# First layer: own projection two tiles ahead, scores as columns of the four-head projection, fold loads in pieces

## The edit

`project0` runs two tiles ahead of `project1`, with three buffers for x (the third is the mean's). The score columns are stored between the two halves of W, so that `project1` is one product of 264 columns and one of 256, in two banks, and ScalarE copies h in two halves. Root and conversion move one tile ahead of `project1`. VectorE takes the first sum of the next tile ahead of this tile's scale. The fold's matrices are loaded in four pieces each; behind layer 2's projection one piece follows each of the last eight loads of x.

```diff
-        self.Bj, self.qj, self.rho = sb("Bj", [P, T, H]), sb("qj", [P, T, H]), sb("rho", [P, H, T])
+        self.factors = sb("factors", [P, 3, T * H])
+        self.Bj, self.qj = [self.factors[:, i, :].rearrange("p (t h) -> p t h", h=H) for i in range(2)]
+        self.rho = self.factors[:, 2, :].rearrange("p (h t) -> p h t", h=H)
...
     def load(self, sp):
+        for k in range(K):
+            self.load_src(sp, k)
+        for k in range(K):
+            self.load_comb(sp, k)
+        self.load_bias(sp)
+
+    def load_src(self, sp, k):
+        sp.dma_start(self.src[:, k, :], self.w[self.mat][k * P:(k + 1) * P, :]).then_inc(self.src_in, 16)
+
+    def load_comb(self, sp, k):
+        r0 = (self.half * K + k) * P
+        sp.dma_start(self.comb[:, k, :], self.w["L3_gnn_W_comb"][r0:r0 + P, :]).then_inc(self.comb_in, 16)
+
+    def load_bias(self, sp):
         nc = self.nc
-        sp.dma_start(self.src, self.w[self.mat].rearrange("(k p) c -> p k c", p=P)).then_inc(self.src_in, 16)
-        half = self.w["L3_gnn_W_comb"].rearrange("(k p) c -> p k c", p=P)[:, self.half * K:(self.half + 1) * K, :]
-        sp.dma_start(self.comb, half).then_inc(self.comb_in, 16)
         sp.dma_start(self.bias, self.bias_from).then_inc(self.bias_in, 16)
         with nc.allow_non_contiguous_dma("a bias vector laid over partitions"):
             sp.dma_start(self.bcol, self.w[self.vec].rearrange("(k p) -> p k", p=P)).then_inc(self.bias_in, 16)
...
-        w0, w1 = sb("w0", [P, K, D]), sb("w1", [P, K, D])
-        w1a = sb("w1a", [P, K, 2 * H])
+        w0, w1x = sb("w0", [P, K, D]), sb("w1", [P, K, D + 2 * H])
+        w1, w1a = [w1x[:, :, 0:D // 2], w1x[:, :, D // 2 + 2 * H:]], w1x[:, :, D // 2:D // 2 + 2 * H]
         nrow = shared[:, PARTS[0][1]:PARTS[0][1] + D]
-        xin = [sb(f"xin{i}", [P, D]) for i in range(2)]
+        xin = [sb(f"xin{i}", [P, D]) for i in range(2)] + [hmean[:]]
...
-        prod = hmean[:].bitcast(U8)
+        prod = F1.factors[:].rearrange("p f n -> p (f n)").bitcast(U8)
...
-        p_s, p_rho = pb("ps", [P, K, 2 * H]), pb("prho", [P, D])
+        p_h2, p_rho = pb("ph2", [P, D]), pb("prho", [P, D])
+        p_w1a = p_h2[:, 0:K * 2 * H].rearrange("p (k c) -> p k c", k=K)
...
-                if warm(t):
-                    sp.wait_ge(res_done, t - 1)
+                if t >= 3:
+                    sp.wait_ge(res_done, t - 2)
...
-            sp.dma_start(w1[:], matrix("L1_gnn_W")).then_inc(w1_in, 16)
+            for i in range(2):
+                sp.dma_start(w1[i], matrix("L1_gnn_W")[:, :, i * D // 2:(i + 1) * D // 2]).then_inc(w1_in, 16)
             features(1, 1)
+            features(2, 2)
             for t in range(1, T):
                 for k in range(NPART):
                     load_rows(t, k)
-                if exists(t + 1):
-                    features(t + 1, (t + 1) % 2)
+                if exists(t + 2):
+                    features(t + 2, (t + 2) % 3)
                 columns(t - 1, (t - 1) % 2)
...
             def project1(t):
                 pe.wait_ge(x1T_ready, t + 1)
-                if not (t == 0):
-                    pe.wait_ge(h_ready, t)
-                for k in range(K):
-                    nc.tensor.matmul(p_h[:], x1T[:, k, :], w1[:, k, :], start=(k == 0), stop=(k == K - 1))
                 if t == 0:
                     pe.wait_ge(w1a_ready, 1)
                 else:
                     pe.wait_ge(score_done, t)
-                for k in range(K):
-                    last = nc.tensor.matmul(p_s[:, 0, :], x1T[:, k, :], w1a[:, k, :], start=(k == 0), stop=(k == K - 1))
-                last.then_inc(h_done, 1)
+                    pe.wait_ge(h_ready, 2 * t)
+                for half, lo, wide in ((p_h, 0, D // 2 + 2 * H), (p_h2, D // 2 + 2 * H, D // 2)):
+                    for k in range(K):
+                        last = nc.tensor.matmul(half[:, 0:wide], x1T[:, k, :], w1x[:, k, lo:lo + wide],
+                                                start=(k == 0), stop=(k == K - 1))
+                    last.then_inc(h_done, 1)
...
             attention_columns()
+            project0(1)
+            transpose0(2, 2)
             for t in range(T):
                 transpose1(t, t % 2)
-                if exists(t + 1):
-                    project0(t + 1)
                 if exists(t + 2):
-                    transpose0(t + 2, t % 2)
+                    project0(t + 2)
+                if exists(t + 3):
+                    transpose0(t + 3, t % 3)
                 project1(t)
...
             def projected(t):
-                act.wait_ge(h_done, t + 1)
-                nc.scalar.copy(scores[:, t, 0:2 * H], p_s[:, 0, :]).then_inc(score_done, 1)
-                nc.scalar.copy(h[:, t, :, 0:d], p_h[:].rearrange("p (h d) -> p h d", d=d)).then_inc(h_ready, 1)
+                act.wait_ge(h_done, 2 * t + 1)
+                nc.scalar.copy(scores[:, t, 0:2 * H], p_h[:, D // 2:D // 2 + 2 * H]).then_inc(score_done, 1)
+                for i, bank in enumerate((p_h, p_h2)):
+                    act.wait_ge(h_done, 2 * t + 1 + i)
+                    nc.scalar.copy(h[:, t, 2 * i:2 * i + 2, 0:d],
+                                   bank[:, 0:D // 2].rearrange("p (h d) -> p h d", d=d)).then_inc(h_ready, 1)
...
-            turned1(0)
+            nc.scalar.copy(w1a.rearrange("p k (i h) -> p k h i", h=H),
+                           p_w1a.rearrange("p k (h i) -> p k h i", h=H)).then_inc(w1a_ready, 1)
             turned0(2)
-            for t in range(1, T):
-                root(t)
+            for t in range(T):
                 if exists(t + 1):
-                    convert(t + 1, (t + 1) % 2, 0)
-                projected(t - 1)
+                    root(t + 1)
+                if exists(t + 2):
+                    convert(t + 2, t % 2, 0)
+                if t > 0:
+                    projected(t - 1)
                 turned1(t)
-                if exists(t + 1):
-                    convert(t + 1, (t + 1) % 2, 1)
-                    convert(t + 1, (t + 1) % 2, 2)
                 if exists(t + 2):
-                    turned0(t + 2)
+                    convert(t + 2, t % 2, 1)
+                    convert(t + 2, t % 2, 2)
+                if exists(t + 3):
+                    turned0(t + 3)
             projected(T - 1)
...
-                nc.vector.scalar_tensor_tensor(out=res[:], in0=res[:], scalar=0.0, in1=xin[b][:],
+                nc.vector.scalar_tensor_tensor(out=res[:], in0=res[:], scalar=0.0, in1=xin[t % 3][:],
...
                 norm(t, t % 2)
+                if exists(t + 1):
+                    sums(t + 1, (t + 1) % 2, 0)
                 scale(t, t % 2)
-                if t == T - 3:
-                    nc.vector.memset(xin[1][96:P, :], 0.0).then_inc(last_pad, 1)
+                if t == T - 4:
+                    nc.vector.memset(xin[(T - 1) % 3][96:P, :], 0.0).then_inc(last_pad, 1)
                 if exists(t + 1):
-                    for k in range(NPART):
+                    for k in range(1, NPART):
                         sums(t + 1, (t + 1) % 2, k)
...
         def load(t, b):
             if warm(t):
                 sp.wait_ge(self.px_done, t - 1)
+            sp.dma_start(self.xin[b][:], self.x_t[t]).then_inc(self.x_in[b], 16)
             if t == at:
                 sp.wait_ge(self.layer1.z_ready, 2 * T)
                 sp.wait_ge(self.layer1.tile_done, T)
-                fold.load(sp)
-            sp.dma_start(self.xin[b][:], self.x_t[t]).then_inc(self.x_in[b], 16)
+                fold.load_bias(sp)
+            if at <= t < at + K:
+                fold.load_src(sp, t - at)
+            if at + K <= t < at + 2 * K:
+                fold.load_comb(sp, t - at - K)
...
-            P2.sync(sp, fold, T - 4)
+            P2.sync(sp, fold, T - 2 * K)
```

More of the change, by code:

```diff
@@ L174, in turn @@
     def turn(self, pe):
-        pe.wait_ge(self.src_in, 16)
+        pe.wait_ge(self.src_in, 16 * K)
         for k in range(K):
@@ L190, in product @@
         if f == 0:
-            pe.wait_ge(self.comb_in, 16)
+            pe.wait_ge(self.comb_in, 16 * K)
             pe.wait_ge(self.turn_read, K)
@@ L301, in layer0_block @@
         ones_set, consts, ident_chain = sem("ones_set"), sem("consts"), sem("ident_chain")
-        rows_in, x_in = [sem(f"rows_in{i}") for i in range(NPART)], [sem(f"x_in{i}") for i in range(2)]
+        rows_in, x_in = [sem(f"rows_in{i}") for i in range(NPART)], [sem(f"x_in{i}") for i in range(3)]
         wself_in, wneigh_in, w1_in, acol_in = sem("wself_in"), sem("wneigh_in"), sem("w1_in"), sem("acol_in")
@@ L400, in late @@
                 if t == 4:
-                    pool.wait_ge(h_done, 1)
+                    pool.wait_ge(h_done, 2)
                 pool.wait_ge(x1_ready, t + 1)
@@ L440, in attention_columns @@
             def attention_columns():
-                pe.wait_ge(w1_in, 16)
+                pe.wait_ge(w1_in, 32)
                 for i in range(H):
@@ L447, in attention_columns @@
```

(41 more changed lines are left out.)

## What the kernel has to compute

```python
x = layernorm(x + relu(x @ w_self.T + (adj @ x[:, 0])[:, None] * w_neigh.sum(1)))   # layer 0
h = x @ W                       # layer 1: four heads of 128
e = leaky(h @ a1 + (h @ a2).T)  # per head; masked by adj, softmax, @ h, elu
x = layernorm(x + elu(softmax(mask(e)) @ h))
x = layernorm(x + attention8(x @ W_lin.T))                                          # layer 2: eight heads of 64
self_f, nb_f = x @ W_self + b_self, (mask @ x / deg) @ W_nb + b_nb                  # layer 3
x = layernorm(x + relu(concat(self_f, nb_f) @ W_comb + b_comb))
```

## The kernel as it stood

| | |
|---|---|
| median of three runs | 2445.89 us (2442.44 to 2446.02) |
| profiled execution | 2447.59 us, span 2445.8 us |
| TensorE busy | 2394.2 us (98%) |
| VectorE busy | 1876.4 us (77%) |
| ScalarE busy | 628.5 us (26%) |
| first stage, 60 to 120 us: TensorE / VectorE / ScalarE busy | 60.00 / 52.43 / 40.54 us |
| the same stretch: granted clock, data moved | 1.00, 311 GB/s |
| 1000 to 1020 us: TensorE busy, granted clock | 17.81 us, 0.91 |

### Its profile

The page is one execution under the profiler, slowest core; times in us unless marked ns, Lnnn a source line. Parts: engine busy times, 40 slices in busy tenths (PEclk is TensorE's granted clock), DMA queues, the critical chain, the costliest instruction groups (busy, mean ns, idle before and its releaser), DMA issues.

```text
span 2445.8 us, 43004 instructions
## 1 busy us (share of the span) xinstructions
PE 2394.2 (98%) x18665; PEld 1465.7 (60%) x18665; DVE 1876.4 (77%) x2155; ACT 628.5 (26%) x1699; POOL 306.0 (13%) x286
## 2 busy tenths in 40 slices
PE   8999999999999999999999999999999999999998
PEld 5555599999999994433333333333333444588786
DVE  6888489999999999789999999999999711111322
ACT  4666510212222222070000000222210311233333
POOL 0000002334243433000000000000000210000000
PEclk9999999999999999999999999999999999999999
DMA  8999400111101113201001001121220443211221
GB/s 252 307 310 286 133 33 18 36 35 35 36 31 37 37 42 99 87 35 36 22 23 29 23 22 40 45 70 61 73 72 17 154 155 95 61 52 52 69 86 61
DMA packets 148271, 193.64 MB, mean 79 GB/s; under 512 B 83776, under 2 KB 85240, under 8 KB 147699
## 3 DMA queue, kind: packets, MB, share of 16 engines
q1 hardware_dynamic: 118099, 151.30, 20.5%
q10 hardware_dynamic: 25824, 25.96, 3.3%
q0 software_dynamic: 4160, 13.63, 1.5%
HBM read 131.65 MB, written 48.13 MB: 74 GB/s over the span
## 4 chain that ended last, share of the span: by engine, by line
PE 54%; DVE 1%; DMA 1%; issue 1%; ACT 0%; POOL 0%; ACTq 0%; SPq 0%; POOLq 0%; DVEq 0%; PEldq 0%
PE a_acc L1375 36%; PE a_acc L1430 9%; PE a_acc L1417 4%; PE a_pz L1430 3%; PE a_pz L1400 3%; DVE a_st L1310 0%; PE a_acc L1390 0%; DMA l_zres<-z 0%; DVE a_wgt L1307 0%; DMA out_dram<-l_zres 0%; DMA hbuf<-x 0%; DVE l_zres L1337 0%; DVE a_mv L1312 0%; DVE shared L1340 0%; DVE l_st L1343 0%
## 5 line engine op out<-in xcount | busy, mean ns | idle before, releaser
L1375 PE MATMUL a_acc<-a_wgt,hbuf 128*32 128x416 f32 x9984 | 874.1, 513 | 5.4 <-DVE a_wgt L1283 5.4
L1375 PEld LDWEIGHTS a_acc<-a_wgt,hbuf 128*32 128x32 f32 x9984 | 299.9, 110 | 579.6 <-issue 573.4
L1044 PE MATMUL a_acc<-hbuf,a_wgt 128*128 128x129 f32 x5408 | 615.7, 276 | 13.2 <-DVE a_wgt L1020 12.9
L1044 PEld LDWEIGHTS a_acc<-hbuf,a_wgt 128*128 128x128 f32 x5408 | 607.3, 192 | 22.4 <-DVE a_wgt L1020 22.4
L1020 DVE SCALAR_TENSOR_TENSOR a_wgt<-shared,f_qj,adjT 128x512 f32<-128x512 f32 (+1 forms) x728 | 586.6, 846 | 39.3 <-PE a_acc L1044 4.1
L1283 DVE SCALAR_TENSOR_TENSOR a_wgt<-shared,f_qj,adjT 128x1664 f32<-128x1664 f32 x208 | 400.4, 1945 | 17.6 <-PE a_acc L1375 1.5
L1283 DVE SCALAR_TENSOR_TENSOR a_wgt<-a_rho_b,f_qj,adjT 128x1664 f32<-128x1664 f32 x208 | 400.3, 1944 | 17.2 <-PE a_acc L1375 1.7
L1430 PE MATMUL a_acc<-l_parts,l_cols 128*128 128x512 f32 x1040 | 256.7, 396 | 4.6 <-DVE shared L1337 1.8
L1430 PEld LDWEIGHTS a_acc<-l_parts,l_cols 128*128 128x128 f32 x1040 | 195.5, 189 | 54.1 <-issue 4.1
L1337 DVE SCALAR_TENSOR_TENSOR l_zres<-a_acc,l_rdeg,l_zres 128x512 f32<-128x512 f32 x10 | 7.5, 751 | 212.2 <-PEq L1434 203.1
L1548 ACT CAST l_cols<-adjT 128x512 fp32r<-128x512 uint8 (+1 forms) x208 | 112.2, 541 | 207.3 <-PE a_acc L1430 108.7
(11 more groups left out here) (203 smaller groups left out, 1762.1 us busy)
## 6 DMA issues: line engine op xcount, KB each, us to landing
shared<-in_adj_dram SPq DMA_DIRECT2D x25, 556.0 KB
l_rest<-in_adj_dram SPq DMA_DIRECT2D x25, 556.0 KB
l_rest<-in_adj_dram SPq DMA_DIRECT2D x25, 551.5 KB
shared<-x SPq DMA_DIRECT2D x39, 256.0 KB, 2.7
x<-l_x POOLq DMA_DIRECT2D x26, 256.0 KB, 4.0
a_xin<-x ACTq DMA_DIRECT2D x26, 256.0 KB, 2.6
x<-a_xin ACTq DMA_DIRECT2D x26, 256.0 KB, 2.0
p_xin<-x SPq DMA_DIRECT2D x26, 256.0 KB, 2.7
```

What stands on the lines that cost most here:

```text
L1044: last = nc.tensor.matmul(bank[m][:, (i - i0) * (d + 1):(i - i0 + 1) * (d + 1)], wgt[n % W][:, i * P:(i + 1) * P], h[:, j, head, :], start ...
L1375: last = nc.tensor.matmul(acc[u % 2][k][32 * g:32 * g + 32, :].rearrange("p (t c) -> p t c", c=32), weights[k], streams[:, :, 32 * g:32 * ...
```

## On the chip

The edit hardly moved the run time (-0.30%).

The changed kernel takes 2438.27 us (median of 12 runs, 2436.34 to 2441.76) where the kernel before, over its 12 runs, takes 2446.11 us. That is 7.84 us less, a ratio of 0.9970 (95% interval 0.9962 to 0.9978). The profiled execution took 2438.51 us, with a span of 2436.7 us.

A forecast was written before the change was run, and what follows sets the result against it. The prediction took the first layer's ScalarE-VectorE loop, nearly as long as TensorE's gapless 8.59 us tile, to limit the gain. Terms of -4 (loop), +3 (stage end) and -5 us (fold loads) sum to -6 us: 2440 us, range 2431 to 2447.

The forecast's parts named there:

- The loop sets the gain, not TensorE's saving: First layer: the ScalarE-VectorE loop is nearly as long as TensorE's 8.59 us tile, so the smaller number counts, not 0.8 us.
- Its size: First layer's loop: 0.23 us wait lost, second copy of h paid for, leaving about 0.15 us a tile, 4 us over 25.
- a wait of 0.23 us: ScalarE's wait on TensorE before the score copy, the only one inside the loop, which the change was to remove.
- the second copy: ScalarE copying h as two of 256 instead of one of 512: an estimated 0.05 to 0.1 us more a tile.
- What the end gives back: End of the first stage: the four-head projection lags by a tile, so nearly one more must follow, some 3 us.
- the removal of the products and the running ahead: First layer, TensorE: eight score products, about 0.8 us a tile, leave it and its projection runs ahead; gain named jointly.
- VectorE's chain, with the sum drawn ahead of the scale, a little shorter than the loop: First layer: VectorE's own chain, with its sum taken before the scale, was put a little below the loop's tile time.
- The fold: Later, at the fold's loads: they stop blocking x, which was to gain 5 us, from stall and lowered clock.
- 4.0 us of stall: TensorE's wait for x behind the fold's loads, expected to go: 4.0 us.
- 1 us of lowered clock: TensorE behind the stall at the fold's loads: some of the lowered clock goes, about 1 us.

## Review

### Why the prediction was right, and which terms were mis-sized

The forecast was 2440 us, made of 4 us gained in the first stage's loop, 3 us given back at its end and 5 us gained at the second fold. The kernel took 2438.27 us, 7.84 us less than before and not 6.

**The main cause** is that the eight narrow score products left TensorE. Before, TensorE had 8.59 us of unbroken work a tile (60.00 us busy from 60 to 120 us), and ScalarE's score copy waited for its last piece. With the score columns alone put into the old kernel the tile took 8.36 us and the kernel 2439.90 us against 2446.57 us. That the score copy now also waits for only the first of two products isn't needed for this: with the narrow products kept and TensorE a tile further ahead, the tile took 8.24 us until TensorE, still at 8.59 us a tile, had used up its lead, and 8.59 us again from there on. The second cause is the fold: with its loads alone changed the kernel took 2441.74 us against 2446.57 us.

**The loop sets the gain, not TensorE's saving: right.** I said that the tile would lose less than the products took, as a loop nearly as long stands behind them: ScalarE's root, conversions and copies, then VectorE's degree and normalisation up to the next root. The eight products took about 0.8 us a tile (154.43 to 155.24 us, start to start; the 24.8 us over 26 tiles of the forecast would be 0.95 us, as busy times overlap). The tile lost 0.29 us (8.59 to 8.30). In the changed kernel VectorE waits 0.38 us a tile for ScalarE's degree, which closes the loop. That this loop is a chain in program order has a rule in the Trainium skill, "PSUM — Partial Sum Buffer", section "Engine vs sequencer instructions": the queues of ScalarE and VectorE are strictly first in, first out. The trace agrees: the two later conversions start in both kernels only behind the copies, at 143.97 and 145.09 us in the changed one, whose copies start at 142.39 and 142.44 us.

**Its size was the step that failed.** I put the gain at 0.15 us a tile, or 4 us, from a wait of 0.23 us less an estimated 0.05 to 0.1 us for the second copy. Measured, it was 0.29 us a tile. Over 22 tiles the root came 6.7 us earlier: 1.16 us of that lies in the first of them (8.98 us before, 7.82 us now), which I had not counted, and 5.50 us in the other 21, of which two took 8.6 us. The copy was sized well: from the first copy of h to the next operation it was 0.47 us (155.49 to 155.96) and became 0.53 us (142.44 to 142.97). The wait was not. The score copy started 1.43 us after the conversion (153.99 to 155.42) and starts 1.11 us after it now (141.28 to 142.39): 0.32 us came out. The profile counts idle time from the end of the last operation, but ScalarE, when nothing holds it, starts the next one 0.09 us before that end (142.39 against 142.30 + 0.18). A wait of 0.23 us hid 0.32 us. ScalarE in the kernel before:

```profile
153.99 1.11 ACT L551 ACTIVATE l_rows<-shared 128x1112 uint8<-128x1112 int32 x1
...
155.96 0.30 ACT L565 ACTIVATE l_x1T<-l_px 128x128 f32<-128x128 f32 x1
```

**What the end gives back: right in mechanism and nearly in size.** I expected some 3 us for one more projection; from the start of the last x1 to the fold it became 10.52 us instead of 7.16, 3.36 us more. With VectorE's sum put back in the changed kernel it was 10.52 us too (247.15 to 257.67). With the lead alone, the narrow products kept, it was 15.40 us (248.29 to 263.69), as the narrow products still followed there and the two projections took 5.40 and 5.37 us.

**The lead was not what shortened the tile.** The forecast named the removal of the products and the running ahead together. With the own projection two tiles ahead and ScalarE's and VectorE's new order alone, the narrow products kept, the tile was back at 8.59 us once TensorE's lead was used up, and the kernel took 2448.30 us against 2446.57 us, no measurable change. With the columns alone the stage from the second tile's root to the fold was 213.4 us, 1.9 us shorter than with the whole change. The lead and the new order together gain 1.9 us in the 22 tiles behind that root (184.62 to 182.69 us) and lose 3.9 us from there to the fold (28.82 to 32.68 us). Columns and fold together without the lead were not tried; the two gains measured alone, 6.67 and 4.83 us, would make it 2435 us, an estimate.

**VectorE's chain, with the sum drawn ahead of the scale, a little shorter than the loop: right.** VectorE waits 0.38 us a tile for the loop. With all three sums put back behind the scale its chain became the longer one: the changed kernel's tile took 8.37 us, and the time was 2438.95 us.

**The fold: right in sum, by two errors that cancel.** Before, the fold's two whole matrices were issued from 991.84 us on, ahead of the load of x at 994.21 us for which TensorE then waited. I took 4.0 us of stall, from the wait of TensorE's weight load, and 1 us of lowered clock. TensorE's own idle time was 3.13 us, and the projection behind it took 5.30 us instead of 3.60, 1.70 us more; together 4.83 us. Layer 2's projection up to the fold took 101.36 us and not 106.40, 5.04 us less, and 101.37 us with the fold's loads alone changed. Added up, the last x1 7.27 us earlier, the 3.36 us given back and these 5.04 us make 8.95 us; 8.65 us of it is there at the second fold, and the medians show 7.84 us.

### What to carry to other kernels

When a producer's work is cut, the gain is what the next loop leaves, and that is found by walking that loop from one operation to itself and taking differences of starts; idle times understate it where operations overlap. A lead of one more tile costs the lagging work at the end of the stage, so it has to earn that in the steady part, and here one part of the change alone showed that it didn't. Nor does a lead help an engine with more work a tile than the loop: TensorE used it up within eight tiles. A bulk load with time to spare belongs behind the small load that the next step waits for; here it was cut in pieces as well.

### What the runs showed of the hardware

A short stall of TensorE can cost more than itself: after 3.13 us without work, one projection of eight 512-column matmuls took 5.30 us where its neighbours took 3.60 us, and the granted clock in it was 0.67, between the levels of 1.2 and 2.4 GHz, against 1.00 in the next one. Where the lead was tried alone, projections behind waits of 2.15 and 1.30 us at the end of the stage took 5.40 and 5.37 us, at 0.67 both. Not every wait does it: behind 1.30 us in the kernel before, and behind 1.30 and 1.23 us in the changed one, the last projections of the stage took 3.70 and 3.77 us at 1.00. What decides it, these runs don't show.

Halving the four-head projection doubled its weight loads to 416, as many as it and the narrow products had together, but added little time. Groups of the changed kernel by form, 0 to 290 us (busy us, mean ns, idle before):

```profile
L512 PEld LDWEIGHTS l_ph<-l_w,l_x1T 128*128 128x128 f32 x416 | 77.0, 190 | 27.0 <-ACT l_x1T L584 15.3 <-issue 0.8
L512 PE MATMUL l_ph<-l_w,l_x1T 128*128 128x264 f32 x208 | 53.1, 398 | 9.6 <-ACT l_x1T L584 9.6
L512 PE MATMUL l_ph<-l_w,l_x1T 128*128 128x256 f32 x208 | 49.1, 379 | 0.0
```

The two halves together keep TensorE busy 98.0 us by the page of the profile, which counts their overlap once, against 93.7 us for the old projection and 24.8 us for the narrow products. The 416 loads lie beside the matmuls, which show no idle time of their own between the halves.
